# Attention of a small vision tower: turned denominators, a mask added with the maximum, and three tiles of split rows

## The chip, the cores and the metric

One Trainium2 chip, one core. The metric is the time of one execution on the device, in microseconds (us). The kernel before took 3803.92 us (median of 3 runs, 3802.94 to 3818.59).

## The reference, cut to what matters

32 images of 224x224 are cut into 32x32 patches, embedded to 64 numbers each, given a class token (so 1025 tokens an image), put through a mixer with a batch norm, and then through one transformer block: causal attention and a mixture of 8 experts. The change is in the attention alone:

```python
h = _rmsnorm(x, ln1_w)
q = (h @ wq.T).reshape(Bx, Tx, NH, HD).transpose(0, 2, 1, 3)      # NH = 4, HD = 16
k, v = ...                                                        # NKV = 2
q = q * cos + _rotate_half(q) * sin; k = k * cos + _rotate_half(k) * sin
k, v = jnp.repeat(k, NREP, axis=1), jnp.repeat(v, NREP, axis=1)
scores = jnp.einsum('bhtd,bhsd->bhts', q, k) / jnp.sqrt(jnp.float32(HD))
scores = jnp.where(causal[None, None], scores, jnp.float32(-1e+30))
att = jax.nn.softmax(scores, axis=-1)
y = jnp.einsum('bhts,bhsd->bhtd', att, v).transpose(0, 2, 1, 3).reshape(Bx, Tx, Cx)
x = x + y @ wo.T
```

## The kernel before, in words

`build` runs four blocks one behind the other: the mixer (`mix`), the batch norm (`normalize`), the attention (`attend`, about 565 to 2332 us of the span), and the experts. Nothing of one block overlaps the next.

In `attend` each query and key is kept to full precision as six products of bf16 parts: a row tile `a_split` of 96 partitions (6 terms x 16) holds them for 4 query and 2 key heads. Attention is done in two passes over the scores. Pass one (`score_for_max`, L1378 and L1373) computes the scores with the queries on partitions, 41 pieces an image (`MAX_ITEMS`) in two PSUM banks by turns; on the diagonal TensorE adds the mask by a second matmul (L1382); VectorE takes each piece's maximum over keys (`take_max`, L1270), 41 an image. Pieces with one head (n of 384 or 512) that end on the diagonal are those of query tiles 2, 3, 6 and 7: four heads each, 16 an image. The maxima are split into three bf16 parts (`split_shift`, L1276 to L1286), turned by TensorE (L1389), copied by ScalarE (L1208), written to DRAM (L1107) and laid as three more rows into `a_biased` (L1111, L1114), which otherwise is a copy of `a_split` (one DMA of 1154 KB an image, L1097). Pass two (`score`, L1405, with the mask matmul L1408) computes the scores again with the keys on partitions and the shift already in them, 18 sets an image (`SETS`); ScalarE takes the exponentials (L1226), and TensorE weighs the values (`weigh_values`, L1423). The values have a column of ones, so the row 16 of each 32 is the denominator.

The queries go in three chunks (`Q_CHUNKS`: 384, 384, 258). At the end of a chunk, ScalarE copies the sums ("gather", L1234); TensorE spreads each denominator over the rows of its head by a matmul with a 0/1 matrix ("denominators", L1459); VectorE takes the reciprocals of all 128 rows in two halves (L1316, L1319) and multiplies ("norm", L1324); TensorE applies the output weights ("output", L1465); VectorE adds the residual (L1332).

Three images further on, the queries and keys are made: six "turn" steps (L1344 on TensorE, L1257 on VectorE, which multiplies by cosines and sines), then GpSimd adds and splits them into bf16 parts (`split_up`, L1177 to L1185), and SyncE writes the parts to DRAM and fetches them back as `a_split` (`lay_out_split`, L1084, L1092). "project_v" (L1354, L1202) makes the values of the image after next.

All engines walk one list, `ORDER`, written out by `attention_order`; each takes the steps of its own kind, in order. One iteration is one image (`now`), with the maxima of the next (`soon`), the values of the one after (`later`) and the turns of the one after that (`last`). "turn", "shift_rows", "denominators" and "output" use one PSUM bank (`shared`) in strict order. The order of the steps before, by set:

```
scores3 values2 gather0 max8 turn0 max9 max10 denominators0
scores4 max11 norm0 max12
scores5 values3 values4 max13 turn1 max14 max15 output0
scores6 max16 max17
...
scores9 values7 values8 gather1 max24 turn4 max25 denominators1
scores10 max26 norm1 max27 max28
scores11 values9 values10 max29 max30 output1
scores12 max31 max32 max33
...
scores15 values13 values14 max39 max40 shift0
scores16 shift_rows0
scores17 values15 values16 values17 gather2 turn5 denominators2 project_v0 norm2 output2
```

On SyncE an iteration loads z and hn, copies `a_split` to `a_biased`, waits for GpSimd's parts, lays them out, places the shift rows, and stores x2. GpSimd's `split_up` waits until every use of `shared` of the iteration before has been read, the residual of its last chunk among them. The loops run over 32 images; the work for images 32 to 34, which do not exist, is done all the same in the last iterations, on padding.

Of the kernel before, what the change touches and what calls it, by code (L numbers as in the profile page):

```python
# [912 lines left out]
N_MAX, N_SETS = len(MAX_ITEMS), len(SETS)  # L913
LAST_SET = [max(t for t, x in enumerate(SETS) if x[0] == c) for c in range(3)]
# [13 lines left out]

def attention_order():

    order, maxima, later, turns = [], 0, [], 0
    after = value_turns()
    for t in range(N_SETS):
        step = later.pop(0) if later else []
        order += [x for x in step if x[0] != "norm"] + [("scores", t)]
        until = min(N_MAX, -(-N_MAX * (t + 1) // (N_SETS - 2)))
        for x in after.get(t, ()):
            order.append(("values", x))
            if x in LAST_SET:
                c = LAST_SET.index(x)  # L940
                order.append(("gather", c))
                later = [[("denominators", c), ("norm", c)], [], [("output", c)]]
        items = [("max", q) for q in range(maxima, until)]
        order += items[:1]
        order += [x for x in step if x[0] == "norm"]
        if not step and t >= 3 and turns < 5:
            order.append(("turn", turns))
            turns += 1
# [6 lines left out]
    for x in later:  # L955
        order += x
    turns_left = [("turn", c) for c in range(turns, 6)]
    return order + [("values", x) for x in after[N_SETS]] + [("gather", 2)] + turns_left + [
        ("denominators", 2), ("project_v", 0), ("norm", 2), ("output", 2)]
# [4 lines left out]
SHARED_KINDS = ("turn", "shift_rows", "denominators", "output")  # L964
SHARED = [x for x in ORDER if x[0] in SHARED_KINDS]

PROLOGUE_SHARED = 3 * 6 + 1

# [20 lines left out]
def attend(nc, chip, dram, images):  # L989
# [4 lines left out]
    with ExitStack() as ctx:  # L994
# [6 lines left out]
        def sb(name, cols, dt=F32):  # L1001
            return ctx.enter_context(nc.sbuf_tensor("a_" + name, [P, cols], dt))
# [10 lines left out]
        biased = [x[:, :].rearrange("p (h n) -> p h n", h=NH + NKV) for x in flat_b]  # L1013
# [11 lines left out]
        unnormed, recip, y = sb("unnormed", 384), sb("recip", 384), sb("y", 384)  # L1025
        x2 = sb("x2", TP)

# [13 lines left out]
        split_loaded = [sem(f"split_loaded{k}") for k in range(2)]  # L1041
        biased_loaded = [sem(f"biased_loaded{k}") for k in range(2)]
        shift_stored = sem("shift_stored")
        shift_placed = [sem(f"shift_placed{k}") for k in range(2)]
# [7 lines left out]
        recip_ready = sem("recip_ready")  # L1052
        y_ready = sem("y_ready")
        x2_stored = sem("x2_stored")
        NSPLIT, NSHIFT, SHIFT_DMAS, N_CLEARED = 5, 5, 2 * 16, 11

        def use(image, step):


            return image.number * len(SHARED) + (PROLOGUE_SHARED + SHARED.index(step) + 1)  # L1060

# [4 lines left out]
        def turn_images(i, k):  # L1066
            return Image(i, k), Image(i, k + 1), Image(i, k + 2), Image(i, k + 3)

        @block.sync
        def _(sp):  # L1070
# [8 lines left out]
            def lay_out_split(m):  # L1079

                sp.wait_ge(split_steps, START + m.times(NSPLIT, NSPLIT))
# [5 lines left out]
                for t in range(TERMS):  # L1087
                    rows = slice(HD * t, HD * (t + 1))
                    for first, n, term in ((0, NH, Q_TERMS[t]), (NH, NKV, K_TERMS[t])):
                        src = bass.AP(parts_dram.tensor, at + first * HD * 3 * TP + term * TP,  # L1090
                                      [[3 * TP, HD], [HD * 3 * TP, n], [1, TP]])
                        sp.dma_start(split[m.slot][rows, first:first + n, :], src)\  # L1092
                          .then_inc(split_loaded[m.slot], 16)

            def copy_biased(m):
                sp.wait_ge(split_loaded[m.slot], START + m.of_slot(16 * 2 * TERMS, 16 * 2 * TERMS))
                sp.dma_start(flat_b[m.slot][0:SPLIT, :], flat[m.slot][0:SPLIT, :])\  # L1097
                  .then_inc(biased_loaded[m.slot], 16)

            def place_shift(m, taken):  # L1100
# [10 lines left out]
                sp.dma_start(biased[m.slot][rows, 0:NH, 0:L],  # L1111
                             bass.AP(rows_dram, at, [[M_COLS * P, 3], [L, NH], [1, L]]))\
                  .then_inc(shift_placed[m.slot], 16)
                sp.dma_start(biased[m.slot][rows, 0:NH, L:TP],  # L1114
                             bass.AP(rows_dram, at + NH * L + 30, [[M_COLS * P, 3], [32, NH], [1, 2]]))\
                  .then_inc(shift_placed[m.slot], 16)
# [10 lines left out]
            copy_biased(first)  # L1127
            lay_out_split(second)
            place_shift(first, PROLOGUE_SHARED)
            for i in range(images // 2):  # L1130
                for k in range(2):
                    now, soon, later, last = turn_images(i, k)


                    sp.wait_ge(shared_read, START + now.times(len(SHARED), PROLOGUE_SHARED))
                    load_z(soon)
                    load_hn(last)
                    copy_biased(soon)

                    sp.wait_ge(max_scores, START + soon.times(N_MAX))  # L1140
                    sp.wait_ge(biased_loaded[later.slot], START + later.of_slot(16))
                    lay_out_split(later)
                    place_shift(soon, use(now, ("shift_rows", 0)))

                    sp.wait_ge(shared_read, START + use(now, ("output", 2)))
                    sp.dma_start(bass.AP(dram["x2"].tensor, now.times(D * TP), [[TP, D], [1, TP]]), x2[0:D, :])\
                      .then_inc(x2_stored, 16)
                    sp.dma_start(bass.AP(dram["x2"].tensor, (images + k) * D * TP + i, [[TP, D], [1, 1]]),
                                 x2[0:D, L:T], allow_slow_non_contiguous=True).then_inc(x2_stored, 16)
            sp.wait_ge(x2_stored, START + 32 * images)  # L1150

            for k in range(2):
# [966 lines left out]
```

## Time and profile before

| | us |
|---|---|
| median of 3 runs | 3803.92 |
| the profiled execution, its own time | 3802.52 |
| its span (first to last instruction) | 3800.7 |
| PE busy | 3140.5 (83%) |
| DVE busy | 2517.8 (66%) |
| ACT busy | 1752.6 (46%) |
| POOL busy | 672.3 (18%) |
| mean granted clock of TensorE | 0.935 |

A row of the profile names a line of the kernel, an engine and an operation, what it writes and reads, how many there are, and then busy time and mean duration. "Idle before" is the time that the engine had nothing under way ahead of the instruction, and the arrow names what ended it. PE's busy time is the union of matmul durations, the tail of each among them, so that a PE shown as busy may still be waiting to issue. The attention stage is 654 to 2330 us with its loop, and it is read by windows, by waits, and as a timeline of one image.

### The profile page before, as it was taken

What the parts mean: (1) busy time and instruction counts of PE and PEld (TensorE: products, weight loads), DVE (VectorE), ACT (ScalarE), POOL (GpSimd) and SP (SyncE); (2) the same over time, 40 slices, a digit from 0 to 9 for tenths busy, and PEclk for the clock granted to TensorE, in tenths of its full rate; (3) what the DMA queues carried; (4) which work ended last, traced back from release to release, by engine and by line L of the source; (5) the groups of instructions that cost most, each with busy time, mean ns of one, the idle gap of its engine ahead of it and who ended that gap; (6) DMA issues with size and microseconds to landing.
All of it is one profiled execution on the core that took longest, in us unless ns stands there. A gap on an engine that the chain in (4) does not pass through costs nothing. (4 is left out here: it accounts for less than half of the span.)

```text
span 3800.7 us, 50188 instructions
## 1 busy us (share of the span) xinstructions
PE 3140.5 (83%) x18724; PEld 1407.5 (37%) x18724; DVE 2517.8 (66%) x3970; ACT 1752.6 (46%) x2747; POOL 672.3 (18%) x404
## 2 busy tenths in 40 slices
PE   6873337888888888888888886999999999999998
PEld 2321113444444444444444442333333333333333
DVE  3884434777767776777777675666666666666666
ACT  4653540444434444434444343555555555555554
POOL 0000003122221222211222211122222122122221
PEclk8986665999999999999999997999999999999999
DMA  3216754344433444333444333000001000000110
GB/s 116 87 61 170 188 144 86 54 80 81 80 63 62 79 81 78 71 65 70 80 81 81 68 58 68 23 23 23 23 23 28 26 23 23 23 23 23 29 31 12
DMA packets 87741, 238.30 MB, mean 63 GB/s; under 512 B 24704, under 2 KB 24704, under 8 KB 84204
## 3 DMA queue, kind: packets, MB, share of 16 engines
q1 hardware_dynamic: 87212, 233.66, 27.9%
q8 instruction: 150, 2.46, 0.3%
q10 hardware_dynamic: 288, 1.44, 0.1%
q14 instruction: 91, 0.75, 0.1%
HBM read 105.25 MB, written 81.87 MB: 49 GB/s over the span
## 5 line engine op out<-in xcount | busy, mean ns | idle before, releaser
L1270 DVE TENSOR_REDUCE a_maxima<-psum 128x1 f32<-128x512 f32 (+4 forms) x1353 | 822.6, 643 | 312.0 <-PE psum L1382 160.7
L1226 ACT ACTIVATE a_probs<-psum 128x516 f32<-128x516 f32 (+5 forms) x1152 | 628.1, 596 | 816.9 <-PE psum L1405 426.1
L1720 ACT ACTIVATE e_gate<-psum,unscale 128x512 f32<-128x512 f32 (+2 forms) x712 | 486.2, 686 | 602.3 <-PE psum L1962 592.5
L1962 PE MATMUL psum<-e_halves,w 128*128 128x512 f16 (+2 forms) x2846 | 726.7, 381 | 19.0 <-ACT e_gate L1720 19.0
L1855 DVE SCALAR_TENSOR_TENSOR e_hidden<-psum,unscale,e_gate 128x512 f32<-128x512 f32 (+2 forms) x711 | 528.1, 745 | 258.9 <-PE psum L1962 192.4
L1378 PE MATMUL psum<-a_split 96*128 96x512 bf16 (+3 forms) x1584 | 471.7, 341 | 104.4 <-DVE a_maxima L1270 92.8
L1962 PEld LDWEIGHTS psum<-e_halves,w 128*128 128x128 f16 (+2 forms) x2846 | 287.2, 107 | 501.9 <-issue 216.9
L1405 PE MATMUL psum<-a_biased 99*128 99x258 bf16 (+5 forms) x2304 | 418.2, 279 | 24.4 <-ACT a_probs L1226 17.6
L1972 PE MATMUL psum<-e_hidden,late 128*64 128x512 f32 (+1 forms) x1048 | 344.8, 629 | 62.9 <-DVE e_hidden L1855 62.5
L1177 POOL TENSOR_TENSOR a_qk<-a_by_cos,a_by_sin 96x1026 f32<-96x1026 f32 x34 | 80.2, 2358 | 1340.7 <-DVE a_x L1332 1284.5
L1423 PE MATMUL psum<-a_probs,a_values 128*32 128x258 f32 (+4 forms) x4608 | 311.3, 387 | 0.0
L1378 PEld LDWEIGHTS psum<-a_split 96*128 96x128 bf16 x1584 | 156.1, 100 | 398.7 <-DVE a_maxima L1270 284.7
L1405 PEld LDWEIGHTS psum<-a_biased 99*128 99x128 bf16 (+1 forms) x2304 | 207.9, 98 | 223.4 <-issue 94.2
L1865 DVE TENSOR_TENSOR e_weighed<-psum,e_spread 128x512 f32<-128x512 f32 x258 | 178.0, 690 | 145.3 <-PE psum L1980 74.8
L1683 POOL TENSOR_TENSOR e_added<-e_added,e_weighed 128x512 f32<-128x512 f32 x128 | 177.1, 1384 | 481.4 <-DVE e_weighed L1865 481.4
L1344 PE MATMUL psum<-a_hn,late 128*96 128x342 f32 x420 | 174.1, 498 | 51.5 <-DMA a_hn<-scratch_hn 41.1
L1382 PE MATMUL psum<-mask_q,ident 128*128 128x128 bf16 x1056 | 213.6, 228 | 0.0
L1976 PE MATMUL psum<-e_hidden,late 126*128 126x512 f32 (+1 forms) x392 | 207.2, 610 | 2.5 <-DVE e_hidden L1855 2.5
L1683 POOL TENSOR_TENSOR e_added<-e_weighed 128x512 f32<-128x512 f32 x64 | 81.2, 1269 | 658.2 <-DVE e_weighed L1865 658.2
L1408 PE MATMUL psum<-mask_k,ident 128*128 128x128 bf16 x1024 | 187.6, 224 | 0.0
L1423 PEld LDWEIGHTS psum<-a_probs,a_values 128*32 128x32 f32 x4608 | 119.5, 109 | 119.7 <-issue 76.5
L737 PE MATMUL psum<-n_h,consts 128*128 128x342 f32 x96 | 50.9, 698 | 133.3 <-DVE n_h L864 133.3
(231 smaller groups left out, 3832.6 us busy)
## 6 DMA issues: line engine op xcount, KB each, us to landing
a_biased<-a_split SPq DMA_DIRECT2D x33, 1154.2 KB, 9.6
a_split<-scratch_parts SPq DMA_DIRECT2D x204, 128.2 KB, 4.7
scratch_parts<-a_parts SPq DMA_DIRECT2D x34, 577.1 KB, 3.6
a_split<-scratch_parts SPq DMA_DIRECT2D x204, 64.1 KB, 5.0
a_hn<-scratch_hn SPq DMA_DIRECT2D x35, 256.5 KB, 5.9
e_x<-scratch_x SPq DMA_DIRECT2D x17, 513.0 KB, 4.3
e_h<-scratch_h SPq DMA_DIRECT2D x17, 513.0 KB, 5.1
a_z<-scratch_z SPq DMA_DIRECT2D x33, 256.5 KB, 4.7
```

The source lines that it names most:

```text
L1226: act.activation(pr[(2 * x + half) % RING][0:keys, :, 0:n], psum[0:keys, b:b + 2, 0:n], ACT.Exp, scale=HD ** -0.5)\
L1270: dve.tensor_reduce(to, got, AX_X, ALU.max).then_inc(max_taken, 1)
L1378: ins = pe.matmul(bank[b][:, a * n:(a + 1) * n], x[0:SPLIT, h + a, P * tile:P * (tile + 1)], x[0:SPLIT, NH + (h + a) // 2, first:first + n ...
L1382: ins = pe.matmul(bank[b][:, (a + 1) * n - P:(a + 1) * n], chip.ident16[:, :], chip.mask_q16[:, :], start=False, stop=True)
L1405: ins = pe.matmul(bank[b][0:keys, 0:n], x[0:BIASED, NH + half, P * j:P * j + keys], x[0:BIASED, 2 * half + a, first:first + n], start=True ...
L1423: ins = pe.matmul(summed[32 * h:32 * (h + 1), first - lo:hi - lo], v[m.slot][:, j, h // 2, :], pr[(2 * t + h // 2) % RING][:, h % 2, 0:n], ...
L1683: pool.tensor_tensor(added[f][:, :], (weighed[0] if p == 1 else added[f])[:, :], weighed[p][:, :], ALU.add).then_inc(adds, 1)
L1720: act.activation(gate[y % GATE_RING][0:held, :], bank[A_BANKS[y % 2]][0:held, :], ACT.Silu, scale=chip.unscale[0:held, 0:1]).then_inc(gate ...
L1855: dve.scalar_tensor_tensor(hidden[i][0:held, :], bank[B_BANKS[y % 2]][0:held, :], chip.unscale[0:held, 1:2], gate[y % GATE_RING][0:held, : ...
L1962: ins = pe.matmul(to[0:held, :], weights[:, at:at + held], cut(halves[slot][b], c), start=part == 0, stop=part == 1)
L1972: return pe.matmul(to[D * half:D * (half + 1)], w2(e // 2, FULL, half), h[e], start=start, stop=stop)
L1976: return pe.matmul(to, w2(PAIRS + q, held), h[NE + j][0:held], start=start, stop=stop)
```

## The change

Five edits, all in `attend` and the order of its steps:

1. "denominators" is gone. At a chunk's end VectorE turns the copied sums in 32x32 blocks, so that the queries lie on partitions, takes the reciprocal of the 12 (or 9) columns that are denominators, multiplies with that broadcast, and turns back (`normalize_chunk`). Four operations, each behind a semaphore of the one before.
2. For the 16 one-head diagonal pieces VectorE adds the mask and takes the maximum in one `tensor_tensor_reduce` (mask in a new tile `causal`, sum written to `allowed`); TensorE no longer adds it.
3. `a_biased` and its copy are gone; three `a_split` tiles take the images by turns, and the shift rows are placed in rows 96 to 98 of the same tile.
4. The order: "output" of chunks 0 and 1 stands one set earlier; turns 1 and 4 stand later. GpSimd's `split_up` waits for turn 5 alone; hn is loaded ahead of z.
5. Steps that belong to images past the last are left out.

```diff
+END_OF_CHUNK = {4: [("norm", 0)], 5: [("output", 0)], 10: [("norm", 1)], 11: [("output", 1)]}
+TURN_AT = {3: 0, 6: 1, 7: 2, 8: 3, 12: 4}
-    return order + [("values", x) for x in after[N_SETS]] + [("gather", 2)] + turns_left + [
-        ("denominators", 2), ("project_v", 0), ("norm", 2), ("output", 2)]
+    return order + [("values", x) for x in after[N_SETS]] + [
+        ("gather", 2), ("turn", 5), ("norm", 2), ("project_v", 0), ("output", 2)]
...
-        flat = [sb(f"split{k}", (NH + NKV) * TP, BF16) for k in range(2)]
-        flat_b = [sb(f"biased{k}", (NH + NKV) * TP, BF16) for k in range(2)]
+        flat = [sb(f"split{k}", (NH + NKV) * TP, BF16) for k in range(3)]
...
+                    if last.number < images:
+                        sp.wait_ge(v_ready, START + now.times(1, 2))
+                        sp.wait_ge(shared_read, START + use(soon, "turn", 5))
+                        load_hn(last)
+                    if soon.number < images:
+                        load_z(soon)
...
-                    split_up(later, now.times(len(SHARED), PROLOGUE_SHARED))
+                    if later.number < images:
+                        split_up(later, use(later, "turn", 5))
...
+            dve.memset(flat[2][SPLIT:P, NH * TP:], 1.0).then_inc(cleared, 1)
+            dve.memset(causal[:, 0:512 - P], 0.0).then_inc(cleared, 1)
+            dve.tensor_copy(causal[:, 512 - P:512], chip.const(C_MASK_Q)).then_inc(cleared, 1)
...
+                if diagonal_alone(q):
+                    dve.tensor_tensor_reduce(allowed[m.times(N_MAX, q) % 2][:, 0:n], got, causal[:, 512 - n:512], 1.0, -3e38,
+                                             ALU.add, ALU.max, mx[:, part, col:col + 1]).then_inc(max_taken, 1)
...
+            def normalize_chunk(m, c):
+                n, w = m.times(3, c), -(-(Q_CHUNKS[c][1] - Q_CHUNKS[c][0]) // 32) * 32
+                cells = by_query[:, 0:w].rearrange("p (b r) -> p b r", r=32)
+                ratio = den_recip[:, 0:w // 32]
+                dve.wait_ge(unnormed_ready, START + n + 1)
+                dve.transpose(by_query[:, 0:w], unnormed[:, 0:w]).then_inc(turned, 1)
+                dve.wait_ge(turned, START + n + 1)
+                dve.reciprocal(ratio, by_query[:, HD:w:32]).then_inc(inverted, 1)
+                dve.wait_ge(inverted, START + n + 1)
+                dve.tensor_tensor(cells, cells, ratio.unsqueeze(2).to_broadcast([P, w // 32, 32]), ALU.mult)\
+                   .then_inc(scaled, 1)
+                dve.wait_ge(scaled, START + n + 1)
+                if n > 0:
+                    dve.wait_ge(shared_ready, START + use_output(n - 1))
+                dve.transpose(y[:, 0:w], by_query[:, 0:w]).then_inc(y_ready, 1)
...
-                    diagonal = first + n == P * (tile + 1)
+                    diagonal = first + n == P * (tile + 1) and not diagonal_alone(q)
```

The order after, by set, around the parts that moved:

```
scores3 values2 gather0 max8 turn0 max9 max10
scores4 max11 norm0 max12 output0
scores5 values3 values4 max13 max14 max15
scores6 max16 turn1 max17
...
scores10 max26 norm1 max27 max28 output1
scores11 values9 values10 max29 max30
scores12 max31 turn4 max32 max33
```

## Rows read from the trace of the kernel before

**Rows 1.** Windows view: stretch, length, busy time (instructions) of each engine, granted clock, DMA share, GB/s.
```profile
654.00:2330.00 1676.00, 1433.70 (x12254) 732.19 (x12252) 1209.64 (x2047) 684.98 (x1344) 344.55 (x159) 0.98 0.40 73
```

**Rows 2.** What touches `a_shift_row`: one instruction an image; durations, first and last start.
```profile
L1208 ACT ACTIVATE a_shift_row<-psum x32: 277/278/278, 702.5 to 2324.2; 99x128 bf16<-99x128 bf16 x32
```

**Rows 3.** Waits, 654 to 2328 us: who waited for whom, total us, times, longest.
```profile
PE psum L1378 <- DVE a_maxima L1270: 90.2, 166, 1.0
...
PE psum L1389 <- DVE a_shift_parts L1286: 47.2, 32, 1.5
...
PE psum L1344 <- DMA a_hn<-scratch_hn: 9.0, 9, 1.8
```

**Rows 4.** Groups of instructions by shape, 640 to 2330 us: busy us, mean ns.
```profile
L1270 DVE TENSOR_REDUCE a_maxima<-psum 128x1 f32<-128x512 f32 x842 | 548.4, 682 | 200.5 <-PE psum L1378 105.9 <-PE psum L1382 52.2 <-PE psum L1373 41.9
...
L1316 DVE RECIPROCAL a_recip<-psum 128x192 f32<-128x192 f32 x64 | 86.5, 1352 | 17.2 <-PE psum L1459 17.2
...
L1324 DVE TENSOR_TENSOR a_y<-a_unnormed,a_recip 128x384 f32<-128x384 f32 x64 | 35.8, 559 | 2.2
...
L1316 DVE RECIPROCAL a_recip<-psum 128x129 f32<-128x129 f32 x32 | 31.1, 970 | 28.5 <-PE psum L1459 28.5
...
L1270 DVE TENSOR_REDUCE a_maxima<-psum 128x1 f32<-128x1 f32 x33 | 4.9, 148 | 0.0
```

**Rows 5.** The page's costliest groups: exponentials, first pass, VectorE on PSUM and SBUF.
```profile
L1226 ACT ACTIVATE a_probs<-psum 128x516 f32<-128x516 f32 (+5 forms) x1152 | 628.1, 596 | 816.9 <-PE psum L1405 426.1
...
L1378 PE MATMUL psum<-a_split 96*128 96x512 bf16 (+3 forms) x1584 | 471.7, 341 | 104.4 <-DVE a_maxima L1270 92.8
...
L1865 DVE TENSOR_TENSOR e_weighed<-psum,e_spread 128x512 f32<-128x512 f32 x258 | 178.0, 690 | 145.3 <-PE psum L1980 74.8
```

**Rows 6.** Timeline (start, us, engine): a chunk's end, one mask matmul, five maxima in a row.
```profile
1314.79 0.88 PE L1459 MATMUL psum<-a_unnormed,consts 128*128 128x384 f32 x2 [0.50 <-DVE a_by_cos L1257]
...
1315.51 0.60 PE L1405 MATMUL psum<-a_biased 99*128 99x258 bf16 x4
...
1325.04 0.22 PE L1382 MATMUL psum<-mask_q,ident 128*128 128x128 bf16 x1
...
1325.10 0.38 PE L1378 MATMUL psum<-a_split 96*128 96x512 bf16 x1
...
1325.30 3.12 DVE L1270 TENSOR_REDUCE a_maxima<-psum 128x1 f32<-128x512 f32 x5 [1.12 <-PE psum L1382]
```

**Rows 7.** Timeline of the end of one image, to the start of the next.
```profile
1331.74 0.26 PE L1389 MATMUL psum<-ident,a_shift_parts 128*99 128x128 bf16 x1 [1.47 <-DVE a_shift_parts L1286]
...
1333.67 0.51 DVE L1257 TENSOR_TENSOR a_by_sin<-psum,consts 96x342 f32<-96x342 f32 x1 [1.99 <-PE psum L1344]
...
1336.87 0.43 DVE L1324 TENSOR_TENSOR a_y<-a_unnormed,a_recip 128x258 f32<-128x258 f32 x1
...
1337.35 0.65 PE L1465 MATMUL psum<-a_y,late 128*64 128x258 f32 x2 [0.49 <-DVE a_y L1324]
...
1337.93 0.34 PE L1405 MATMUL psum<-a_biased 99*128 99x384 bf16 x1
...
1338.53 2.36 POOL L1177 TENSOR_TENSOR a_qk<-a_by_cos,a_by_sin 96x1026 f32<-96x1026 f32 x1 [41.13 <-DVE a_x L1332]
```

**Rows 8.** Timeline, VectorE in the experts' stage: three small operations.
```profile
2519.47 0.25 DVE L1792 RECIPROCAL e_per_group<-e_per_group 128x16 f32<-128x16 f32 x1
...
2521.95 0.29 DVE L1798 TENSOR_TENSOR e_one_hot<-e_one_hot,consts 128x128 f32<-128x128 f32 x1
...
2524.26 1.27 DVE L1801 TENSOR_TENSOR e_one_hot<-e_one_hot,e_per_group 128x128 f32<-128x128 f32 x1
```

**Rows 9.** Timeline, GpSimd, the same stretch.
```profile
2519.32 1.27 POOL L1683 TENSOR_TENSOR e_added<-e_added,e_weighed 128x512 f32<-128x512 f32 x1 [2.77 <-DVE e_weighed L1865]
2524.11 1.27 POOL L1683 TENSOR_TENSOR e_added<-e_added,e_weighed 128x512 f32<-128x512 f32 x1 [3.52 <-DVE e_weighed L1865]
```

**Rows 10.** Timeline of the attention's start: VectorE clears tiles.
```profile
565.95 1.77 DVE L1248 MEMSET a_biased<- 32x2052 bf16 x1 [0.48 <-issue]
```

More of the change, by code:

```diff
@@ L913, with diagonal_alone @@
 N_MAX, N_SETS = len(MAX_ITEMS), len(SETS)
+def diagonal_alone(q):
+    tile, _, heads, first, n, _ = MAX_ITEMS[q]
+    return tile < TILES and heads == 1 and first + n == P * (tile + 1)
 LAST_SET = [max(t for t, x in enumerate(SETS) if x[0] == c) for c in range(3)]
@@ L926, in value_turns @@
     return turns
+END_OF_CHUNK = {4: [("norm", 0)], 5: [("output", 0)], 10: [("norm", 1)], 11: [("output", 1)]}
+TURN_AT = {3: 0, 6: 1, 7: 2, 8: 3, 12: 4}
 def attention_order():
-    order, maxima, later, turns = [], 0, [], 0
+    order, maxima = [], 0
     after = value_turns()
     for t in range(N_SETS):
-        step = later.pop(0) if later else []
-        order += [x for x in step if x[0] != "norm"] + [("scores", t)]
+        ends = END_OF_CHUNK.get(t, ())
+        order += [x for x in ends if x[0] == "output"] + [("scores", t)]
         until = min(N_MAX, -(-N_MAX * (t + 1) // (N_SETS - 2)))
@@ L939, in attention_order @@
             if x in LAST_SET:
-                c = LAST_SET.index(x)
-                order.append(("gather", c))
-                later = [[("denominators", c), ("norm", c)], [], [("output", c)]]
+                order.append(("gather", LAST_SET.index(x)))
         items = [("max", q) for q in range(maxima, until)]
         order += items[:1]
[L945 to L948, printed above, removed]
+        order += [x for x in ends if x[0] != "output"]
+        if t in TURN_AT:
+            order.append(("turn", TURN_AT[t]))
         order += items[1:]
@@ L954, in attention_order, with owner, image_steps, shared_uses @@
         maxima = until
-    for x in later:
-        order += x
-    turns_left = [("turn", c) for c in range(turns, 6)]
-    return order + [("values", x) for x in after[N_SETS]] + [("gather", 2)] + turns_left + [
-        ("denominators", 2), ("project_v", 0), ("norm", 2), ("output", 2)]
+    return order + [("values", x) for x in after[N_SETS]] + [
+        ("gather", 2), ("turn", 5), ("norm", 2), ("project_v", 0), ("output", 2)]
 ORDER = attention_order()
-SHARED_KINDS = ("turn", "shift_rows", "denominators", "output")
-SHARED = [x for x in ORDER if x[0] in SHARED_KINDS]
+SHARED_KINDS = ("turn", "shift_rows", "output")
 PROLOGUE_SHARED = 3 * 6 + 1
+def owner(image, kind, x):
+    return image + {"max": 1, "shift": 1, "shift_rows": 1, "project_v": 2, "turn": 3}.get(kind, 0)
+def image_steps(image, images):
+    return [(kind, x) for kind, x in ORDER if 0 <= owner(image, kind, x) < images]
+def shared_uses(images):
+    uses, n = {(m, "turn", c): 6 * m + c + 1 for m in range(3) for c in range(6)}, PROLOGUE_SHARED
+    uses[0, "shift_rows", 0] = PROLOGUE_SHARED
+    for m in range(images):
+        for kind, x in image_steps(m, images):
+            if kind in SHARED_KINDS:
+                n += 1
+                uses[owner(m, kind, x), kind, x] = n
+    return uses
 class Image:
@@ L1051, in attend, with use, use_output @@
         unnormed_ready = sem("unnormed_ready")
-        recip_ready = sem("recip_ready")
+        turned, inverted, scaled = sem("turned"), sem("inverted"), sem("scaled")
         y_ready = sem("y_ready")
         x2_stored = sem("x2_stored")
-        NSPLIT, NSHIFT, SHIFT_DMAS, N_CLEARED = 5, 5, 2 * 16, 11
-        def use(image, step):
-            return image.number * len(SHARED) + (PROLOGUE_SHARED + SHARED.index(step) + 1)
+        NSPLIT, NSHIFT, SHIFT_DMAS, N_CLEARED = 5, 5, 2 * 16, 14
+        uses = shared_uses(images)
+        def use(image, kind, x):
+            return uses[image.number, kind, x]
+        def use_output(n):
+            return uses[n // 3, "output", n % 3]
         start_counts(nc, counts)
@@ L1216, in _ @@
                     now, soon, later, _ = turn_images(i, k)
-                    for kind, x in ORDER:
+                    for kind, x in image_steps(now.number, images):
                         if kind == "scores":
@@ L1300, in _ @@
                     now, soon, later, last = turn_images(i, k)
-                    for kind, x in ORDER:
+                    for kind, x in image_steps(now.number, images):
                         if kind == "turn":
@@ L1426, in weigh_values, with output @@
                 ins.then_inc(summed_sets, 1)
+            def output(m, c):
+                w = Q_CHUNKS[c][1] - Q_CHUNKS[c][0]
+                pe.wait_ge(y_ready, START + m.times(3, c + 1))
+                pe.wait_ge(shared_read, START + use(m, "output", c) - 1)
+                pe.matmul(shared[0:D, 0:w], chip.o_w[:, :], y[:, 0:w], start=True, stop=True).then_inc(shared_ready, 1)
             for n in range(3):
@@ L1438, in _ @@
                     now, soon, later, last = turn_images(i, k)
-                    for kind, x in ORDER:
-                        at = use(now, (kind, x)) if kind in SHARED_KINDS else None
+                    for kind, x in image_steps(now.number, images):
                         if kind == "scores":
```

136 lines of the change are left out of this document (54 added, 82 removed).

## The prediction, made before the changed kernel ran

> **What bounds the kernel now.** I read the windows first. The loop of the attention lasts 1676 us, and one instruction an image, from the first to the last 31 images apart, gives a period of (2324.2 - 702.5)/31 = 52.3 us [rows 1, 2]. In it PE is shown busy 1433.7/32 = 44.8 us and VectorE 37.8 us; neither is full. ScalarE and GpSimd have room. So the period is that of two engines that take turns: PE fills a bank, VectorE takes its maximum, and both walk one fixed list. The waits say the same: PE waits 90.2 us in all for a maximum, 47.2 us for the shift parts and 9.0 us for hn [rows 3], while VectorE is idle 466 us [rows 1]. A stretch gets shorter only if the engine that paces it gets less to do. I take three parts: the middle of an image (up to the turned shift), its tail, and the two ends of the stage. Everything outside the attention stays.
>
> **Denominators.** Gone on PE: a matmul pair a chunk, 1315.51 - 1314.79 = 0.72 us for the large ones [rows 6], about 1.9 us an image, with a wait of 0.5 us ahead of this one for the bank. On VectorE a large chunk cost 2 x 1.35 + 0.56 = 3.26 us, the small one 2 x 0.97 (the second half 0.07 less) + 0.43 = 2.3 us [rows 4, 7]. What takes their place has no row for a 32x32 turn. A copy at 128x384 can't be far from the two-input operation of that size, 0.56 us; the lower end I take as half that, the upper as twice. The reciprocal of 12 columns is the 0.25 us of 16 columns [rows 8]; the product stays 0.56 us, with a broadcast input as at L1801 or a plain one as at L1798. With 0.03 us at each of three waits: 0.56 + 0.25 + 0.56 + 0.56 + 0.09 = 2.0 us, and 0.43 x 3 + 0.25 + 0.09 = 1.65 us for the small chunk. VectorE saves 1.25 us at each of the first two chunks and 0.7 us at the third.
>
> **Mask with the maximum.** PE loses 16 matmuls an image. From one mask matmul to the next instruction is 1325.10 - 1325.04 = 0.06 us [rows 6], so 1.0 us an image, spread over places where PE mostly waits for VectorE. On VectorE a maximum of 512 lasts 682 ns, and five in a row take 3.12 us, 0.62 each, since they overlap [rows 4, 6]. An addition of the same size from PSUM and SBUF lasts 690 ns [rows 5]; the pass over the data is therefore the same. What is added is to get the maximum out of the accumulator. Bounds: nothing, and one smallest operation, 148 ns [rows 4]. I take 0.09 (that operation less the 0.06 by which neighbours overlap), 16 x 0.09 = 1.4 us an image. The Trainium skill (VectorE: DVE Perf Modes, Two Vector instructions with no wait between them) says that an operation that writes out its accumulator is two instructions, which speaks for the upper end; by it the term would be up to 16 x 0.15 = 2.4 us.
>
> **The middle.** VectorE: -2 x 1.25 + 1.4 = -1.1 us. PE: -1.4 (two denominators) - 1.0. But the order gives some of it back. "output" now stands one set earlier, right behind the norm: PE issues max12 and then can do nothing until VectorE has finished max11 and 2.0 us of norm, where it used to do the next set's scores and values. That leaves VectorE without maxima afterwards for the 0.8 us of output, the scores and the weighing, about 3 us. Followed through, set by set, with the durations above, PE is 1.4 us late at max13, level again by scores10, and ahead by 0.7 us at the shift rows. With 0.06 us more for each masked maximum the 0.7 us is gone. So: 0.7 us an image, bounds -0.5 and 2.
>
> **The tail.** Before, from the turned shift at 1331.74 to the next image's first score at 1337.93 it takes 6.19 us [rows 7]. Turn 5 ends on VectorE at 1333.67 + 0.51 = 1334.18, 2.44 us in. Then the norm of 1.65 us would end 4.1 us in, output follows and lasts 1337.93 - 1337.35 = 0.58 us, and the next image would start at 4.75 us: 1.4 us earlier. The shift rows, written and fetched meanwhile, should be there by about then. But now GpSimd starts too: it waited for the residual, at 1338.53 [rows 7], and after the change starts as turn 5 ends, with two additions of 2.36 us. The experts' stage shows what that does. L1801, 128x128 with both inputs in SBUF, lasts 1.27 us where L1798 of the same size lasts 0.29; it began at 2524.26, GpSimd's addition ran from 2524.11 to 2525.38, and it ended 0.15 us after that. The reciprocal at 2519.47 had a GpSimd addition beside it as well (2519.32) and was not held [rows 8, 9]. So the norm's product (two SBUF inputs) waits for GpSimd's first addition: it can't end before 2.44 + 0.05 + 2.36 + 0.29 = 5.1 us, the turn back adds 0.46, output 0.6. That makes 6.25 us, and the tail is 0.1 us longer than before. The Trainium skill (SBUF — State Buffer, Who interferes with whom) calls it an exclusive lock on a port pair that VectorE and GpSimd share, held for the full instruction; the trace agrees. Bounds of the tail: 1.4 us shorter (no hold), 2.3 longer (below).
>
> **One DMA fewer, hn earlier.** The 1154 KB copy an image ran beside the load of hn. PE's 9.0 us of waits for hn are 0.3 us an image [rows 3], and the granted clock of 0.98 [rows 1] is short stretches at the lower level (1.2 GHz), after such stops among others. I take 0.6 us for both, bounds 0 and 1. The third tile's wait on the scores of the image three back is long met. The ScalarE copies, the turns and the residuals cost what they did, in another place.
>
> **Per image:** 0.7 - 0.1 + 0.6 = 1.2 us, over 31 images 37 us.
>
> **The ends.** The last iteration loses all maxima, turns and the projection. What is left is ScalarE's 628.1/32 = 19.6 us of exponentials [rows 5] at least, and at most PE's 44.8 us less a first pass of 471.7/33 = 14.3 us [rows 5], 30.5 us, plus waits for norms. I take 28 us, a saving of 24 (bounds 18 to 30). The two iterations before it lose the turns, 2 us each: 28 us in all. At the start VectorE clears one more tile, 1.77 us [rows 10], plus a small memset and a copy with gaps of half a us: 3.4 us before the first load may start; the first image's maxima, with VectorE pacing, add 16 x 0.09 = 1.4 us. Together -5 us.
>
> **The sum:** 3802.5 (the profiled execution, span 3800.7 and 1.8 around it) - 37 - 28 + 5 = 3742.5. The median of the runs, 3803.9, is 1.4 us above that execution, so I forecast 3743 us.
>
> **Rivals.**
> 1. *The norm isn't held and the last tail is short* (GpSimd gets its port only behind VectorE, or the turn costs half). Then the tail gives 1.4 us an image instead of -0.1, 31 x 1.5 = 46 us more: 3697 us. For it: the reciprocal was not held. Against: L1801 was, and it has the product's form.
> 2. *GpSimd keeps the port through two additions.* L1177 and L1180 have no wait between them. If the product gets in only behind the second, the tail is 2.3 us longer still: 31 x 2.3 = 71 us, 3743 + 71 = 3814 us, slower than before. The place is the norm of chunk 2, and it decides from a hold of about 4.3 us instead of 2.4. No row has two GpSimd additions with VectorE waiting, so it stays open; a waiting engine is usually served at the end of an instruction, as L1801 was.
> 3. *The masked maximum runs at half rate* (two inputs and an accumulator). Then 512 columns cost 0.53 us more, 16 of them with 384 and 512 by halves 7.5 us an image, nearly all on the pacing engine: +6 us, 3743 + 31 x 6 = 3929 us. Against: the plain two-input operation takes 690 ns for 512 columns, full rate [rows 5]; what the accumulator adds is the only thing not seen.
> 4. *The longer stops of PE at the outputs* (2.3 us at chunk 0) bring more stretches at 1.2 GHz, and the middle gives nothing: -1.2 us an image, 3780 us. The tail's stop of 1.47 us [rows 7] is the longest now and does not bring the clock down each time.
> 5. *The change does not do what it says.* The mask on PE could only stay if the pieces were not the ones named; the counts settle that. I give it nothing.
>
> **How the numbers follow.** My forecast 0.5, rival 1 0.19, rival 4 0.15, rival 2 0.1, rival 3 0.06. The range: the middle's bounds alone are -37 to +40 us, the ends' +-8. From 3685, a little under rival 1, to 3815, which takes in rival 2, about 0.85 is held. 0.5% is 19 us, about what a measurement of this kernel can tell from no change. Under 3785 lie rival 1, nearly all of the forecast's case and half of rival 4: 0.74. Within 3785 to 3823: the rest of rival 4, the edge of the forecast's and most of rival 2: 0.16. Above: the rest of rival 2 and rival 3: 0.1.
>
> **What would show each step.** In the changed profile: 32x32 turns near 0.56 us; reciprocals near 0.25; masked maxima at 0.7 to 0.85 us with PE's mask rows down by half; the product of chunk 2 at about 2 us against 0.56 in chunks 0 and 1 (the hold), with GpSimd's first addition ending just before it; PE waiting for y at outputs 0 and 1 by 1.5 to 2.3 us; no wait for hn; the last image near 28 us; a period of 51.1 us. A period over 52.3 or masked maxima over 1 us would prove me wrong.

## The result, and the profile after

The changed kernel takes 3884.72 us (median of 4 runs, 3883.45 to 3887.54), the kernel before 3806.93 beside it (4 runs). The ratio is 1.02 [1.0176, 1.0224]: slower by 2%, where the prediction had it faster (3743 us).

The windows of the changed kernel, the loop and its end with the last image (columns as in [rows 1]):

```profile
654.00:2365.00 1711.00, 1405.42 (x11147) 690.73 (x11147) 1123.11 (x2556) 662.42 (x1299) 321.65 (x145) 0.89 0.27 47
2365.00:2420.00 55.00, 33.81 (x260) 13.28 (x256) 9.07 (x20) 21.45 (x40) 0.74 (x1) 0.73 0.07 15
```

The instruction that marks the images, as in [rows 2], now 32 of them:

```profile
L1231 ACT ACTIVATE a_shift_row<-psum x32: 277/278/278, 651.2 to 2364.2; 99x128 bf16<-99x128 bf16 x32
```

The period is (2364.2 - 651.2)/31 = 55.26 us against 52.3. That is 31 x 2.96 = 92 us more. The first mark lies 1.9 us later than before's first (649.3), and from the last image's mark to the end it takes 3881.7 - 2364.2 = 1517.5 us, where before took 3800.7 - (2324.2 - 53.6) = 1530.1: 12.7 less (rounded). 92 + 2 - 13 = 81 us, the difference of the two spans. So the loss is in the period of the image, and what the reader is to notice in the first row is the granted clock: 0.89 where [rows 1] has 0.98. An image has 22 fewer matmul records (360 for 382), and yet PE is busy 1405.42/(1711/55.26) = 45.4 us in it, more than the 44.8 of before.

Waits of the changed kernel, 654 to 2328 us (who waited for whom, total us, times, longest):

```profile
PE psum L1468 <- DVE a_y L1335: 172.0, 90, 2.4
...
PE psum L1426 <- DVE a_shift_parts L1317: 44.2, 30, 1.5
...
PE psum L1415 <- DVE a_maxima L1298: 28.7, 92, 0.6
PE psum L1415 <- DVE a_maxima L1301: 25.3, 64, 0.6
```

The wait for hn of [rows 3] is gone, that for maxima is down from 90.2 to 54 us, and one has come that is larger than all others: 90 times 1.9 us for y, three times an image. The page's line of the clock, in tenths, by 40 slices of the span; the attention is slices 7 to 25:

```profile
PEclk8986665898898889898898897899999999999999
```

One such stop, in the timeline (start, us, engine, and in brackets the idle time before and who ended it):

```profile
1333.08 0.39 PE L1415 MATMUL psum<-a_split 96*128 96x512 bf16 x1 [0.22 <-DVE a_maxima L1298]
1333.55 0.56 DVE L1326 STREAM_TRANSPOSE a_by_query<-a_unnormed 128x384 f32<-128x384 f32 x1
1334.15 0.23 DVE L1328 RECIPROCAL a_den_recip<-a_by_query 128x12 f32<-128x12 f32 x1
1334.41 0.56 DVE L1330 TENSOR_TENSOR a_by_query<-a_by_query,a_den_recip 128x384 f32<-128x384 f32 x1
1335.00 0.58 DVE L1335 STREAM_TRANSPOSE a_y<-a_by_query 128x384 f32<-128x384 f32 x1
...
1335.63 1.54 PE L1468 MATMUL psum<-a_y,late 128*64 128x384 f32 x2 [2.16 <-DVE a_y L1335]
...
1337.11 1.46 PE L1441 MATMUL psum<-a_split 99*128 99x384 bf16 x4
...
1340.60 0.69 DVE L1301 TENSOR_REDUCE a_maxima<-psum 128x1 f32<-128x512 f32 x1 [2.84 <-PE psum L1415]
```

PE stands for 2.16 us with nothing to do, and what follows runs at 1.2 GHz: the output pair takes 1.54 us and four scores 1.46 us. The kernel e10 (below) shows 0.86 and 0.82 us for them at 2.4 GHz:

```profile
1307.26 0.82 PE L1442 MATMUL psum<-a_split 99*128 99x384 bf16 x4
...
1313.02 0.86 PE L1469 MATMUL psum<-a_y,late 128*64 128x384 f32 x2
```

Three windows of the changed kernel, over the stop, over what follows it, and a little later, show the granted clock (third number from the end) at 1.00, 0.50 and 1.00:

```profile
1333.50:1335.60 2.10, 0.00 (x0) 0.00 (x0) 2.00 (x6) 0.23 (x1) 0.00 (x0) 1.00 0.90 179
1335.60:1339.00 3.40, 3.37 (x10) 0.93 (x14) 1.10 (x2) 0.97 (x2) 0.00 (x0) 0.50 1.08 130
1340.00:1341.00 1.00, 0.78 (x6) 0.11 (x2) 0.40 (x1) 0.00 (x0) 0.00 (x0) 1.00 1.18 125
```

Read in this way, in windows of 1 us from 700 to 2100 us, the changed kernel has 75 stretches at the lower level in 25.3 images, and 74 of them start between 1 us before and 3 us after the output that ends a stop for y. That is three an image, one for each of the three stops; in all 11.9 us of an image's 55.26 are at half clock (3.3 us behind output 2, 4.5 behind output 0, 4.0 behind output 1). The kernel before has 11 such stretches in 26.8 images, 1.9 us an image.

VectorE waits 2.84 us for its next maximum behind this stop. The image's tail, somewhat earlier:

```profile
1314.96 0.26 PE L1426 MATMUL psum<-ident,a_shift_parts 128*99 128x128 bf16 x1 [1.48 <-DVE a_shift_parts L1317]
...
1317.32 0.46 DVE L1326 STREAM_TRANSPOSE a_by_query<-a_unnormed 128x288 f32<-128x288 f32 x1
1317.48 2.35 POOL L1199 TENSOR_TENSOR a_qk<-a_by_cos,a_by_sin 96x1026 f32<-96x1026 f32 x1 [43.58 <-DVE a_by_sin L1283]
1317.82 0.22 DVE L1328 RECIPROCAL a_den_recip<-a_by_query 128x9 f32<-128x9 f32 x1
1318.07 2.08 DVE L1330 TENSOR_TENSOR a_by_query<-a_by_query,a_den_recip 128x288 f32<-128x288 f32 x1
...
1319.79 2.58 POOL L1202 TENSOR_TENSOR a_parts<-a_by_cos,a_by_sin 96x1026 bf16<-96x1026 f32 x1
1320.18 0.48 DVE L1335 STREAM_TRANSPOSE a_y<-a_by_query 128x288 f32<-128x288 f32 x1
1320.71 0.65 PE L1468 MATMUL psum<-a_y,late 128*64 128x258 f32 x2 [2.01 <-DVE a_y L1335]
1321.30 0.34 PE L1441 MATMUL psum<-a_split 99*128 99x384 bf16 x1
```

Here the forecast can be laid over the rows: 6.34 us from the turned shift to the next score (forecast 6.25), GpSimd's addition ends at 1319.83 and the product that began beside it at 1320.15. The product was held by one addition, not through both. Groups by shape, 640 to 2420 us, for the new operations:

```profile
L1298 DVE CUSTOM_DVE_ANT_0 a_allowed<-psum,a_causal 128x512 f32<-128x512 f32 x252 | 163.5, 686 | 32.3 <-PE psum L1415 32.3
...
L1330 DVE TENSOR_TENSOR a_by_query<-a_by_query,a_den_recip 128x288 f32<-128x288 f32 x32 | 61.4, 1920 | 1.1
L1298 DVE DVE_READ_ACCUMULATOR2_ANT a_maxima<- 128x1 f32 x504 | 41.5, 82 | 0.0
...
L1326 DVE STREAM_TRANSPOSE a_by_query<-a_unnormed 128x384 f32<-128x384 f32 x64 | 36.4, 569 | 20.7 <-ACT a_unnormed L1257 20.7
L1330 DVE TENSOR_TENSOR a_by_query<-a_by_query,a_den_recip 128x384 f32<-128x384 f32 x64 | 35.7, 558 | 2.2
```

### The profile page after: what moved, and what is told of

Its sections match the earlier page's. It is cut to its first block and busy times, and to the rows that moved or that the text cites. A ratio compares the mean times of both kernels' runs of the same rounds, so it can differ in the third digit from the quotient of the medians.

```text
span 3881.7 us, 48732 instructions
## 1 busy us (share of the span) xinstructions
PE 3144.7 (81%) x17855; PEld 1380.0 (36%) x17855; DVE 2442.5 (63%) x4517; ACT 1751.5 (45%) x2742; POOL 655.9 (17%) x394
## 5 line engine op out<-in xcount | busy, mean ns | idle before, releaser
L1301 DVE TENSOR_REDUCE a_maxima<-psum 128x1 f32<-128x512 f32 (+3 forms) x800 | 511.6, 663 | 294.1 <-PE psum L1415 182.4
L1415 PE MATMUL psum<-a_split 96*128 96x512 bf16 (+3 forms) x1536 | 490.9, 365 | 78.6 <-DVE a_maxima L1298 29.3
L1441 PE MATMUL psum<-a_split 99*128 99x258 bf16 (+5 forms) x2304 | 453.9, 301 | 8.1 <-DMA a_split<-scratch_shift 4.2
L1298 DVE CUSTOM_DVE_ANT_0 a_allowed<-psum,a_causal 128x384 f32<-128x384 f32 (+1 forms) x512 | 299.1, 618 | 166.9 <-PE psum L1415 166.2
L1459 PE MATMUL psum<-a_probs,a_values 128*32 128x258 f32 (+4 forms) x4608 | 359.3, 434 | 0.0
L1441 PEld LDWEIGHTS psum<-a_split 99*128 99x128 bf16 (+1 forms) x2304 | 226.1, 104 | 209.4 <-issue 114.8
L1468 PE MATMUL psum<-a_y,late 128*64 128x384 f32 (+1 forms) x192 | 99.7, 609 | 184.8 <-DVE a_y L1335 184.8
L1381 PE MATMUL psum<-a_hn,late 128*96 128x342 f32 x384 | 157.8, 494 | 45.1 <-DMA a_hn<-scratch_hn 35.0
L1459 PEld LDWEIGHTS psum<-a_probs,a_values 128*32 128x32 f32 x4608 | 128.5, 118 | 155.2 <-issue 104.4
```

The lines of the kernel that those rows point to most:

```text
L1298: dve.tensor_tensor_reduce(allowed[m.times(N_MAX, q) % 2][:, 0:n], got, causal[:, 512 - n:512], 1.0, -3e38, ALU.add, ALU.max, mx[:, part, ...
L1301: dve.tensor_reduce(to, got, AX_X, ALU.max).then_inc(max_taken, 1)
L1415: ins = pe.matmul(bank[b][:, a * n:(a + 1) * n], x[0:SPLIT, h + a, P * tile:P * (tile + 1)], x[0:SPLIT, NH + (h + a) // 2, first:first + n ...
L1441: ins = pe.matmul(bank[b][0:keys, 0:n], x[0:BIASED, NH + half, P * j:P * j + keys], x[0:BIASED, 2 * half + a, first:first + n], start=True ...
L1459: ins = pe.matmul(summed[32 * h:32 * (h + 1), first - lo:hi - lo], v[m.slot][:, j, h // 2, :], pr[(2 * t + h // 2) % RING][:, h % 2, 0:n], ...
```

## The experiments

The theory after this reading: the three stops for y lower the clock, and they come from where "output" stands in the list (one set after "norm"; it was two). Rivals: the hold of the product by GpSimd; the turns, which were moved late; the mask in the maximum. Twelve kernels tell these apart, in three groups of four, each group on one chip beside the kernel before (medians 3795.14, 3790.34 and 3798.21 us; ratios are to these, and where kernels of different groups are compared, I take the difference of their ratios times 3800 us). All the periods below are worked out as above from the first and last mark.

**The old places of output and turns** (`e1_old_places`), in the changed kernel:

```diff
-END_OF_CHUNK = {4: [("norm", 0)], 5: [("output", 0)], 10: [("norm", 1)], 11: [("output", 1)]}
-TURN_AT = {3: 0, 6: 1, 7: 2, 8: 3, 12: 4}
+END_OF_CHUNK = {4: [("norm", 0)], 6: [("output", 0)], 10: [("norm", 1)], 12: [("output", 1)]}
+TURN_AT = {3: 0, 5: 1, 7: 2, 8: 3, 9: 4}
```

> The changed kernel with the outputs of chunks 0 and 1 one set later and turns 1 and 4 one and three sets earlier, as in the kernel before; all else as changed. Theory A (PE's stop at the outputs brings TensorE's clock down, and the lower clock is the loss): the stops at outputs 0 and 1 (1.6 to 2 us) go, the granted clock of the loop rises from 0.89 to 0.96 or more, the period falls from 55 us to about 52, the time to about 3790 us or less. Theory B (VectorE's new operations pace the loop, wherever the output stands): clock may rise, but the period stays over 54 us and the time over 3860 us.

Measured: 3688.83 us, 0.9721 [0.9694, 0.9749]. Two lines of the list turn a loss of 2% into a gain of 3%. The period is (2175.3 - 641.6)/31 = 49.47 us at a clock of 0.96 (700 to 2100 us), lower than theory A had it.

**PE kept busy in the same stops** (`e2_pe_kept_busy`): each output is preceded by six matmuls of 512 columns whose result is overwritten (work added), and waits for y only behind them.

```diff
-                pe.wait_ge(y_ready, START + m.times(3, c + 1))
                 pe.wait_ge(shared_read, START + use(m, "output", c) - 1)
+                for _ in range(6):
+                    pe.matmul(shared[:, :], chip.ident16[:, :], chip.spread16[:, 0:512], start=True, stop=True)
+                pe.wait_ge(y_ready, START + m.times(3, c + 1))
```

> The changed kernel with six matmuls of 512 columns (results overwritten by the output) ahead of each wait for y, so that PE works while it waits; the order and every wait stay. Theory A (clock): the granted clock of the loop rises to 0.96 or more and the time falls to about 3790 us although the stops are still there. Theory C (the stops themselves cost the time, the clock is a side effect): time 3870 to 3900 us, as the wait for y is as long as before.

Measured: 3746.96 us, 0.9872 [0.9838, 0.9906]: (1.02 - 0.9872) x 3800 = 125 us faster than the changed kernel, with 18 useless matmuls more an image.

**GpSimd later** (`e3_gpsimd_later`), which lets the product of chunk 2 pass first:

```diff
                     if later.number < images:
+                        pool.wait_ge(y_ready, START + now.times(3))
                         split_up(later, use(later, "turn", 5))
```

> The changed kernel with one wait more on GpSimd: it starts to split only when chunk 2's norm is done. Theory of the hold: the product of chunk 2 goes from 2.0 us to 0.46, the tail from shift_rows to the next image is 1.5 us shorter, and 31 x 1.5 = 47 us are gained (3838 us), or more if the shorter stop ahead of output 2 also keeps the clock up. Rival: the next image waits for the shift rows' DMA instead, the gain is under 20 us.

Measured: the one kernel here whose runs don't agree, median 3838.78 us over 9 runs: three took 3765 to 3781 us with a mean clock of 0.911 to 0.917 over the span, six 3826 to 3858 us with 0.889 to 0.897. The ratio on record, 0.9946 [0.992, 0.9972], is of the three alone. In the profiled one (3765.43 us) no product takes over 559 ns, and the clock of the loop is 0.95 with the stops at outputs 0 and 1 still there. How often the clock falls differs from run to run, so e3 prices nothing by itself, and that its median is the 3838 us expected is luck.

**Both edits** (`e4_both`, e1 and e3 together):

> The old places of outputs and turns together with GpSimd's later start. If A and the hold are both right, about 3840 - 95 = 3740 us, faster than the kernel before by 1 to 2%; the loop's clock at 0.97. If B is right, over 3830 us.

Measured: 3628.89 us, 0.9556 [0.9521, 0.9591], 60 us under e1, about the 62 us by the periods (49.47 against 47.47).

Of the two lines of e1, **only the outputs** (`e5_outputs_only`: `END_OF_CHUNK` of e1 alone) and **only the turns** (`e6_turns_only`: `TURN_AT` of e1 alone):

> Of the old places only those of the two outputs (one set later); turns 1 and 4 stay late as changed. If the outputs' early place makes the stop and the stop the low clock, this alone gives most of e1's 196 us: 3690 to 3720 us. If the late turns matter as much, it stays over 3780 us.

> Of the old places only those of turns 1 and 4; the outputs stay early as changed. If the outputs are the cause: 3860 to 3890 us. If the turns (which used to fill PE's queue ahead of the output) are: under 3780 us.

Measured: 3651.9 us, 0.9636 [0.9602, 0.9669], and 3872.73 us, 1.0217 [1.017, 1.0263]. The whole loss is the outputs'. e1 was expected at about 3790 us or less, e4 at 3740 and e5 at 3690 to 3720: all three came out lower, so the expectations underrated what the stops cost.

The late turns are a gain of 32 us once the outputs stand right (e5 against e1), and in part, it seems, by the clock. Both kernels have one stop of 2.0 us for y an image, at output 2. In windows of 1 us, the clock falls within 2 us of that output in 29 images of 29 in e1 and in 8 of 29 in e5 (0.96 and 0.98 over 1400 us; 3.4 and 1.5 us an image at half clock). So the length of the stop alone does not decide; why the one falls each time and the other seldom is not shown.

Windows 700 to 2100 us, first the kernel before, then the changed one, then e2, e5:

```profile
700.00:2100.00 1400.00, 1198.95 (x10274) 613.09 (x10266) 1014.60 (x1719) 573.41 (x1126) 294.38 (x135) 0.98 0.40 74
```

```profile
700.00:2100.00 1400.00, 1152.32 (x9128) 568.48 (x9125) 920.83 (x2091) 537.85 (x1061) 281.99 (x127) 0.89 0.28 48
```

```profile
700.00:2100.00 1400.00, 1228.34 (x10263) 615.77 (x10343) 996.51 (x2271) 584.64 (x1147) 304.39 (x138) 0.99 0.30 53
```

```profile
700.00:2100.00 1400.00, 1201.63 (x10477) 607.72 (x10475) 1056.85 (x2403) 620.61 (x1220) 311.73 (x141) 0.98 0.31 55
```

And PE's wait for y in the same stretch, the changed kernel, e2, e5:

```profile
PE psum L1468 <- DVE a_y L1335: 146.6, 76, 2.2
```

```profile
PE psum L1470 <- DVE a_y L1335: 47.0, 78, 0.9
```

```profile
PE psum L1468 <- DVE a_y L1335: 56.4, 29, 2.0
```

Divided by the images in 1400 us (1400 over the period), an image has:

| kernel | period us | PE busy | wait for y | clock |
|---|---|---|---|---|
| before | 52.30 | 44.8 | 0.5 | 0.98 |
| changed | 55.26 | 45.5 | 5.8 | 0.89 |
| e2 | 51.10 | 44.8, 3.9 of it useless | 1.7 | 0.99 |
| e5 | 48.23 | 41.4 | 1.9 | 0.98 |

(3.9 is the 105.9 us that the row of the added matmuls shows in this stretch, over 27.4 images; the row holds 410 of them, where 492 weight loads show how many ran, so that 3.9 is a little low and 1.7 a little high. Before's wait is 12.3 us there.) In e2 PE is held up at outputs as long as in the changed kernel, 3.9 + 1.7 = 5.6 us against 5.8, only it does not stand still. The period is 4.2 us shorter and the useful busy time 45.5 - 40.9 = 4.6 us. That is the price of the clock; 11.9 us an image at half clock, as counted above, would cost 5.9 us at most. From e2 to e5 another 2.9 us goes, with the hold-ups at outputs 0 and 1 themselves. So of 7.0 us an image that the place of "output" cost, about 4.2 is half clock and 2.9 the stop.

**The same fault put into the kernel before** (`e9_before_outputs_early`). Turns 1 to 4 go to the sets that are then free; nothing else is changed:

```diff
-                later = [[("denominators", c), ("norm", c)], [], [("output", c)]]
+                later = [[("denominators", c), ("norm", c)], [("output", c)]]
```

> The kernel before, with nothing changed but the outputs of chunks 0 and 1 one set earlier (turns 1 to 4 shift to the free sets 6 to 9). If the early output alone is the cause, the old kernel must lose by it too: its norm takes 3.3 us, so the stops are longer, the loop's clock falls under 0.92 and the time rises by 60 us or more, to over 3850 us. If the stop only hurts together with the new norm: within 20 us of 3795 us.

Measured: 3991.41 us, 1.0514 [1.0478, 1.055]; period (2502.5 - 645.3)/32 = 58.0 us. Its windows and its wait:

```profile
700.00:2100.00 1400.00, 1136.92 (x9262) 569.74 (x9263) 915.52 (x1546) 515.61 (x1016) 262.48 (x121) 0.93 0.35 66
```

```profile
PE psum L1465 <- DVE a_y L1324: 113.7, 72, 2.8
```

Here the wait for y is 113.7/24.1 = 4.7 us an image, 4.3 more than before, and PE's busy time 47.1, 2.3 more; period +5.7. So the list alone does it, without any turn of 32x32 or masked maximum. The clock fell less than expected (0.93, not under 0.92), the time rose by more.

**The denominators alone** (`e11_denominators_alone`): the kernel before with `normalize_chunk`'s four steps at "norm", "denominators" left out of what PE and VectorE do; mask, tiles, places and ends as before.

> The kernel before with the turned denominators alone (no spreading matmul; order, masks, copy, GpSimd and the last iterations as before, so there is no hold). My prediction's terms for this part: VectorE 1.25 us less at each of two chunks, PE 0.7 us less at each, and 1.4 us of tail: about 3 to 4 us an image if all of it shows, 3795 - 100 = 3690 us. If, as I took it in the prediction, the middle gives back all but a part: about 2 us an image, 3730 us or more.

Measured: 3669.9 us, 0.9659 [0.9637, 0.968], period 48.4: 128 us, 3.9 us an image, more than was expected at best (3690 us).

**The mask back on PE** (`e7_mask_on_pe`): e4 with `diagonal_alone` returning False.

> e4 with all masks added by TensorE again, so the masked maximum is undone alone. From its 80 ns accumulator reads (spacing 0.61 us, the same as a plain maximum) I expect VectorE unchanged and PE 16 x 0.06 = 1.0 us an image longer, half of it behind VectorE: 3629 + 16 = 3645 us. If the mask matmuls were wholly hidden, 3629 us; if they kept TensorE's clock up, less than that.

Measured: 3649.87 us, 0.9635 [0.9596, 0.9674]: 30 us over e4 by the ratios, 20 us by the periods (48.1 against 47.47), so 0.6 to 1 us an image. A view of the changed kernel tells why it costs VectorE nothing. Three masked maxima and what follows:

```profile
1309.13 0.08 DVE L1298 DVE_READ_ACCUMULATOR2_ANT a_maxima<- 128x1 f32 x1
1309.13 0.69 DVE L1298 CUSTOM_DVE_ANT_0 a_allowed<-psum,a_causal 128x512 f32<-128x512 f32 x1
...
1309.74 0.08 DVE L1298 DVE_READ_ACCUMULATOR2_ANT a_maxima<- 128x1 f32 x1
1309.74 0.68 DVE L1298 CUSTOM_DVE_ANT_0 a_allowed<-psum,a_causal 128x512 f32<-128x512 f32 x1
...
1310.35 0.08 DVE L1298 DVE_READ_ACCUMULATOR2_ANT a_maxima<- 128x1 f32 x1
1310.35 0.69 DVE L1298 CUSTOM_DVE_ANT_0 a_allowed<-psum,a_causal 128x512 f32<-128x512 f32 x1
```

They follow each other by 0.61 us, no more than the plain maxima of [rows 6] (0.62); reading the accumulator out, 82 ns, lies beside the start of the next.

**e4 with PE kept busy** (`e8_e4_kept_busy`): five added matmuls ahead of the wait for the shift parts, three ahead of each wait for y.

> e4 with five 512-column matmuls ahead of the wait for the shift parts and three ahead of each wait for y (all overwritten). e4's loop has a granted clock of 0.96 and its periods are 46.6 us where the clock holds, 47.7 to 51.3 where it falls. If the falls come from these stops, all periods are 46.6 us or less: about 3629 - 31 x 0.9 = 3600 us. If they come from the wait for the shift rows' DMA alone, or the matmuls delay others, 3630 us or more.

Measured: 3652.06 us, 0.9638 [0.9604, 0.9672], so 31 us slower than e4, not faster. The clock is 1.00 from 700 to 2100 us, but the period is 48.25 us against 47.47: filling the stops costs more than it brings here, where the clock is at 0.97 anyway.

**The best version** (`e10_best`, e5's outputs, late turns, and e3's wait) and **the same with the copy back** (`e12_best_with_copy`, a DMA of 1154 KB an image from the loaded tile to a tile that nobody reads: work added):

> The changed kernel with the outputs one set later (e5) and GpSimd's later start (e3), turns left late. e5 is 3652 us; GpSimd's start gave 60 us from e1 to e4. If the two add, 3590 to 3610 us; if the next image then waits for the shift rows' DMA, the gain is 1 us an image less and it is about 3625 us.

> e10 with a dead copy of the 96 rows of a_split to a spare tile once an image, at the place of the old one (1154 KB, read by nobody). It prices the copy that the change takes away. By my term of 0.6 us an image: 10 to 19 us over e10. If the copy was free: within 5 us of e10.

Measured: 3607.77 us, 0.9497 [0.9472, 0.9522], and 3609.82 us, 0.9498 [0.948, 0.9516]. The copy was free. e10 beats the kernel before by 5%, the changed one by (1.02 - 0.9497) x 3800 = 267 us; it differs from the latter in two numbers and one wait. Its window and its waits:

```profile
700.00:2100.00 1400.00, 1235.56 (x10807) 623.26 (x10806) 1040.97 (x2473) 642.52 (x1262) 311.41 (x143) 0.99 0.32 55
```

```profile
PE psum L1427 <- DVE a_shift_parts L1318: 44.2, 30, 1.5
...
PEld psum L1442 <- DMA a_split<-scratch_shift: 15.1, 30, 1.8
...
PE psum L1469 <- DVE a_y L1336: 13.2, 29, 2.4
```

The period is (2086.8 - 643.8)/31 = 46.55 us. The wait for y is 0.4 us an image. The weight load of the next image's first score now waits 0.5 us each time for the DMA of the shift rows, but beside the output pair: that score starts 0.58 us behind the output (1343.65 and 1344.23 us in one image), as it did before (1337.35 and 1337.93). The matmuls themselves wait for this DMA twice in 1400 us, 2.6 us in all, so it is close behind, and costs next to nothing yet.

## Why the prediction was wrong

**The middle: the step that failed.** The prediction followed the list by hand "with the durations above" and had PE "1.4 us late at max13, level again by scores10, and ahead by 0.7 us at the shift rows". The stops were seen and rightly sized (1.5 to 2.3 us; 2.16 and 1.62 shown at outputs 0 and 1), but every duration behind them was one at 2.4 GHz. What follows each stop runs in part at 1.2 GHz, and that costs 4.2 us an image, where the term was nil. With hold-ups of the same length and the clock at 0.99, e2 has a period of 51.10 us, and the forecast was 51.1. So the miss of the period, 55.26 - 51.1 = 4.2 us, is the clock's in size. That the rest agrees to a tenth is in part luck, as terms in it missed both ways: the masked maxima were put at 1.4 us of VectorE's time and cost it nothing, and the copy, which shares a term of 0.6 us with hn, was worth 0.07.

**Rival 4** had this mechanism and a chance of 0.15, but let it only cancel the middle (1.2 us an image, 3780 us). Its argument was "The tail's stop of 1.47 us [rows 7] is the longest now and does not bring the clock down each time." The second half holds: the kernel before has such a stop in each image and 11 low stretches in 26.8 images. The first does not, as [rows 3] has a stop of 1.8 us for hn, and neither says anything of three stops an image, two of them of about 2 us. Those brought the clock down nearly every time. The Trainium skill (TensorE: Matmul & The Clock Gate, A second HAM failure mode: psum-queue depth-cycling) describes a kernel whose PE idles a little between groups of matmuls, and whose clock goes back and forth between its two levels. The changed kernel agrees as to the falls, with three an image, and e2 as to their cause, with 0.99 against 0.89 at hold-ups of the same length.

**What the list hid.** The denominators' new operations were rightly costed (turns 0.57 and 0.47 us, reciprocals 0.23 and 0.22, product 0.56), and by themselves they bring 3.9 us an image (e11): with "output" of chunks 0 and 1 two sets behind "norm" PE waits for y only 6.2 us in 1400. The prediction saw that the order "gives some of it back" and took it as given. The list should have been judged as an edit of its own: putting "output" two sets on brings the changed kernel (1.02 - 0.9636) x 3800 = 214 us (e5), and one set on costs the kernel before 193 us (e9).

**Mask.** Forecast +0.09 us each on VectorE, measured about 0; with PE's 1.0 us less it brings 0.6 to 1 us an image (e7, whose interval and e4's only just lie apart). Rival 3 (half rate) is out: 686 ns for 512 columns.

**The tail** was right: one hold of 2.08 us, none by the second addition (rival 2 out), none for the reciprocal or the turns (0.22, 0.46 and 0.48 us beside GpSimd, forecast 0.46). Rival 1 was out as a forecast, but its price of 1.5 us an image, 46 us, is about what the hold proved to cost: e1 to e4 60 us, e5 to e10 53 us. **The copy** was put at part of 0.6 us an image; it is 2 us in all, 0.07 an image, within the error of the measurement (e12).

**Start and end** were +5 and -28, measured +1.9 and -12.7. Of the first not much can be said, as the first mark comes anywhere from 638.0 to 651.2 us in these runs. The second is a miss of 15 us, the largest behind the clock's. The last image was put at 28 us; from the residual that ends the one before it (2368.53) to its own (2410.77) it takes 42.2 us at a clock of 0.78:

```profile
2368.53:2410.77 42.24, 32.63 (x254) 12.88 (x253) 7.02 (x15) 21.07 (x39) 0.00 (x0) 0.78 0.04 7
```

In e2, with the same waits for y filled, the same stretch takes 36.1 us at 1.00 (2227.94 to 2264.00):

```profile
2227.94:2264.00 36.06, 28.67 (x269) 12.69 (x272) 7.02 (x16) 20.84 (x39) 0.00 (x0) 1.00 0.04 9
```

So about 6 us of that miss is the lower clock, and 8 us come at full clock too: ScalarE is busy 20.8 us of the 36 and PE 28.7, near the forecast's 19.6 and 30.5, but they also wait for each other.

**What stays open:** why the times of e3 spread as they do, why a stop of 2.0 us brings the clock down each time in e1 and seldom in e5, and how much of the 4.2 us each of the three stops costs (only its share of the low stretches is shown).

## What to carry to other kernels

Where two engines walk a fixed list, the distance between "norm" and "output" is a term of its own: put a matmul that needs another engine's result behind at least as much matmul work as that engine needs for it. Price a stop of PE not by its length alone, but with what may follow at half clock, above all when stops come several times in a period, and count in the trace after how many of them the clock falls. Start GpSimd's SBUF work behind VectorE's last two-input operation on SBUF, when something waits for that operation: one wait on GpSimd was worth 53 to 60 us here.

## What the runs showed of the hardware

Three stops of 1.6 to 2.2 us in each 55 us took the granted clock from 0.98 to 0.89: it was at 1.00 during the stop shown and at 0.50 once the matmuls came back. One stop of 2.0 us an image gave 0.96 in one order of steps (e1) and 0.98 in another (e5). A VectorE operation held by GpSimd is let in between two additions that follow without a wait, and the second addition then lasts 2.58 us where it lasts 2.35 in e10, without the held operation. The read of the accumulator behind a masked maximum (82 ns) does not lengthen a row of them.
